# A graph network block's last stages in one VectorE-driven block: tanh with the statistics, scores as products, a search by four bits

## The diff under test

The tanh phase and both blocks of the choosing phase become one block, with all loops written out. Statistics of token block s-3 and their aggregate of s-4 are put between the tanh work of s and the add of s-2; TensorE turns block t+1 before it multiplies block t, and ScalarE copies t+1 before the tanh of t. The norm writes straight to `k.XN`, and the score is one VectorE product with `wr` (copied to all partitions) and its running sum; the turns, the copies and the thin products on TensorE are gone. The search takes eight digits: 15 candidates at once, one comparison of 15x49 elements to bf16, one reduction, one product over partitions, and five small steps. The add of `k.XN` to `k.X` moves behind the places, in 7 pieces of 7 blocks.

```diff
-def convolved(nc, k):
...
-                first(0, 0)
-                first(1, 1)
-                last(0, 0)
-                with dve.Fori(1, PAIRS, 1) as i:
-                    first(i * 2, 0)
-                    last(i * 2 - 1, 1)
-                    first(i * 2 + 1, 1)
-                    last(i * 2, 0)
...
+                turn(0)
+                for t in range(NB):
+                    if t + 1 < NB:
+                        turn(t + 1)
+                    project(t)
...
+                keep(0)
+                for t in range(NB):
+                    if t + 1 < NB:
+                        keep(t + 1)
+                    bend(t)
+                act.wait_ge(mv_ok, NB)
+                nc.scalar.activation(scale[:, :], meanvar[:, :, 1], ACT.Sqrt, bias=k.eps[:, 0:1]).then_inc(std_ok, 1)
...
-                    for c in range(DC):
-                        nc.tensor.matmul(ps_w[b][:, 0:1], tok.xnT[b][:, c, :], wr[:, c, :], start=(c == 0), stop=False)
-                    return nc.tensor.matmul(ps_w[b][:, 0:1], k.ones[0:1, :], br[:, :], start=False, stop=True)
...
-                with dve.Fori(0, BITS, 1) as i:
-                    loop_link = Chain(dve, chain, i * STEPS + 5)
-                    loop_link(v.tensor_tensor(cand[:, :], u[:, :], bit[:, :], ALU.bitwise_or))
-                    to_float(loop_link, cand)
-                    v.tensor_scalar(hit[:, :], score[:, :], least_f, 0.0, ALU.is_ge, ALU.add, accum_out=part[:, :]).then_inc(ready, 1)
-                    dve.wait_ge(counted, i + 1)
...
+                for s in range(NB + 4):
+                    if s < NB:
+                        wait_past(dve, turned, s - 1)
+                        sums(s)
+                    if 0 <= s - 3 < NB:
+                        statistics(s - 3)
+                    if s < NB:
+                        scaled(s)
+                    if 0 <= s - 2 < NB:
+                        joined(s - 2)
+                    if 0 <= s - 4 < NB:
+                        aggregate(s - 4)
...
+                def dot(t):
+                    dve.wait_ge(xn_ok, t + 1)
+                    wait_past(dve, dot_ok, t - 1)
+                    v.scalar_tensor_tensor(out=product[t % 2][:, :], in0=k.XN[:, t, :], scalar=1.0, in1=wr[:, :],
+                                           op0=ALU.mult, op1=ALU.mult, accum_out=score[:, t:t + 1]).then_inc(dot_ok, 1)
+
+                normed(0)
+                for t in range(NB):
+                    if t + 1 < NB:
+                        normed(t + 1)
+                    dot(t)
...
+                for d in range(DIGITS):
+                    link(v.tensor_tensor(cand[:, :], shifted[:, d, :], u[:, 0:1].to_broadcast([P, KINDS]), ALU.bitwise_or))
+                    to_float(least[:, :], cand[:, :], KINDS)
+                    link(v.tensor_tensor(hits[:, :, :], score[:, :].unsqueeze(1).to_broadcast(H3),
+                                         least[:, :].bitcast(F32).unsqueeze(2).to_broadcast(H3), ALU.is_ge))
+                    v.tensor_reduce(part[:, :], hits[:, :, :], AX.X, ALU.add).then_inc(ready, 1)
+                    dve.wait_ge(counted, d + 1)
+                    link(v.scalar_tensor_tensor(out=taken[:, :], in0=ps_c[:, 0:KINDS], scalar=float(TOPK), in1=digit[:, :],
+                                                op0=ALU.is_ge, op1=ALU.mult))
+                    link(v.tensor_reduce(largest[:, :], taken[:, :], AX.X, ALU.max))
+                    link(v.tensor_copy(largest_i[:, :], largest[:, :]))
+                    link(v.tensor_single_scalar(largest_i[:, :], largest_i[:, :], 28 - 4 * d, ALU.logical_shift_left))
+                    link(v.tensor_tensor(u[:, :], u[:, :], largest_i[:, :], ALU.bitwise_or))
...
                 v.tensor_copy(place[:, :], before[:, :]).then_inc(places_ok, 1)
+                for t in range(0, NB, 7):
+                    v.tensor_tensor(k.X[:, t:t + 7, :], k.X[:, t:t + 7, :], k.XN[:, t:t + 7, :], ALU.add)
```

More of the change, by code:

```diff
@@ L2263, in _, with choose @@
                 sp.wait_ge(stored, 32)
-def convolved(nc, k):
[L2268 to L2285, removed]
+def choose(nc, k):
+    DIGITS, KINDS = 8, 15
+    with Phase(nc, "choose") as ph:
+        w2, wr, br = ph.sb("w2", [GH + 1, D]), ph.sb("wr", [P, D]), ph.sb("br", [P, 1])
+        aT, a2 = [ph.sb(f"aT{b}", [GH + 1, P]) for b in range(2)], [ph.sb(f"a{b}", [P, GH]) for b in range(2)]
+        th, stats = [ph.sb(f"th{b}", [P, D]) for b in range(2)], [ph.sb(f"stats{b}", [P, 6]) for b in range(3)]
+        meanvar, scale, score = ph.sb("meanvar", [P, NB, 2]), ph.sb("scale", [P, NB]), ph.sb("score", [P, NB])
+        zero, product = ph.sb("zero", [P, D]), [ph.sb(f"product{b}", [P, D]) for b in range(2)]
+        digit, digit_i = ph.sb("digit", [P, KINDS]), ph.sb("digit_i", [P, KINDS], I32)
+        shifted = ph.sb("shifted", [P, DIGITS, KINDS], I32)
+        u, largest_i = ph.sb("u", [P, 1], I32), ph.sb("largest_i", [P, 1], I32)
+        cand, flip, least = (ph.sb(s, [P, KINDS], I32) for s in ("cand", "flip", "least"))
+        hits, part, taken, largest = ph.sb("hits", [P, KINDS, NB], BF16), ph.sb("part", [P, KINDS]), ph.sb("taken", [P, KINDS]), ph.sb("largest", [P, 1])
+        above, equal, before, tot, scan, chosen, a, c = (
+            ph.sb(s, [P, NB]) for s in ("above", "equal", "before", "tot", "scan", "chosen", "a", "c"))
+        room, place = ph.sb("room", [P, 1]), ph.sb("place", [P, NB], I32)
+        ps_t, ps_y = ([ph.ps(f"{s}{b}", [P, 512]) for b in range(2)] for s in ("ps_t", "ps_y"))
+        ps_c, ps_p, ps_n = (ph.ps(s, [P, 512]) for s in ("ps_c", "ps_p", "ps_n"))
+        loaded, zeroed, cleared, ones_ok = (ph.sem(s) for s in ("loaded", "zeroed", "cleared", "ones_ok"))
+        added, a_ok, turned, aT_ok, y_ok, th_ok, done = (
+            ph.sem(s) for s in ("added", "a_ok", "turned", "aT_ok", "y_ok", "th_ok", "done"))
+        stats_ok, mv_ok, std_ok, scale_ok, xn_ok, dot_ok = (
+            ph.sem(s) for s in ("stats_ok", "mv_ok", "std_ok", "scale_ok", "xn_ok", "dot_ok"))
+        chain, ready, counted, places_ok, spread = (ph.sem(s) for s in ("chain", "ready", "counted", "places_ok", "spread"))
@@ L2292, in _ @@
                 sp.dma_start(w2[GH:GH + 1, :], k.gcn_b2.rearrange("(a n) -> a n", a=1)).then_inc(loaded, 16)
[L2294 to L2309, removed]
-                first(0, 0)
-                first(1, 1)
-                last(0, 0)
-                with dve.Fori(1, PAIRS, 1) as i:
-                    first(i * 2, 0)
-                    last(i * 2 - 1, 1)
-                    first(i * 2 + 1, 1)
-                    last(i * 2, 0)
-                first(NB - 1, 0)
-                last(NB - 2, 1)
-                last(NB - 1, 0)
@@ L2323, in _ @@
[L2323 to L2349, removed]
@@ L2352, in choose @@
[L2352 to L2367, removed]
+                sp.dma_start(wr[:, :], k.wr.rearrange("d a -> (d a)").partition_broadcast(P)).then_inc(loaded, 16)
@@ L2368, in _ @@
+                sp.dma_start(br[:, :], k.br.partition_broadcast(P)).then_inc(loaded, 16)
                 sp.wait_ge(zeroed, 1)
@@ L2370, in _, with turn, project @@
                 sp.wait_ge(cleared, 16)
+            @block.tensor
+            def _(pe):
+                pe.wait_ge(loaded, 64)
+                pe.wait_ge(ones_ok, 2)
+                def turn(t):
+                    pe.wait_ge(a_ok, t + 1)
+                    wait_past(pe, aT_ok, t - 1)
+                    nc.tensor.transpose(ps_t[t % 2][0:GH, 0:P], a2[t % 2][:, :], k.ident[:, :]).then_inc(turned, 1)
+                def project(t):
+                    pe.wait_ge(aT_ok, t + 1)
+                    wait_past(pe, th_ok, t - 1)
+                    nc.tensor.matmul(ps_y[t % 2][:, 0:D], aT[t % 2][:, :], w2[:, :], start=True, stop=True).then_inc(y_ok, 1)
+                turn(0)
[4 more added lines that the diff above has]
+                for d in range(DIGITS):
+                    pe.wait_ge(ready, d + 1)
+                    nc.tensor.matmul(ps_c[:, 0:KINDS], k.ones[:, :], part[:, :], start=True, stop=True).then_inc(counted, 1)
+                pe.wait_ge(ready, DIGITS + 1)
+                nc.tensor.matmul(ps_c[:, 0:1], k.ones[:, :], part[:, 0:1], start=True, stop=True)
+                nc.tensor.matmul(ps_p[:, 0:NB], k.upper[:, :], equal[:, :], start=True, stop=True)
+                nc.tensor.matmul(ps_n[:, 0:NB], k.ones[:, :], equal[:, :], start=True, stop=True).then_inc(counted, 1)
+                pe.wait_ge(ready, DIGITS + 2)
+                nc.tensor.matmul(ps_p[:, 0:NB], k.upper[:, :], chosen[:, :], start=True, stop=True)
+                nc.tensor.matmul(ps_n[:, 0:NB], k.ones[:, :], chosen[:, :], start=True, stop=True).then_inc(counted, 1)
@@ new lines, in _, with keep, bend @@
+            @block.scalar
+            def _(act):
+                def keep(t):
+                    act.wait_ge(turned, t + 1)
+                    wait_past(act, y_ok, t - 1)
```

(99 more changed lines are left out.)

## The program it belongs to

```python
xn = _layernorm(x)
h  = relu(gcn_conv(xn, src, dst, W1, b1))            # 6250 x 64
x  = x + tanh(gcn_conv(h, src, dst, W2, b2)) + linear_attention(xn)
xn = _layernorm(x)                                   # 256 wide, no gain, no bias
weights = xn @ wr + br                               # one score per token
_, idx  = top_k(weights, 3125); sel_idx = idx[:3124]
y = (gelu(xn[sel_idx] @ w1 + b1) @ w2 + b2) * weights[sel_idx]
x = x + xn + zeros.at[sel_idx].set(y)
```

## Where the time went without the edit

| stage | us from the span's start | length, us | granted clock |
|---|---|---|---|
| tanh, 49 blocks | 6530.8 to 6635.2 | 104.4 | 0.50 |
| statistics and square root | 6636.0 to 6676.2 | 40.2 | 0.50 |
| norm and scores | 6676.2 to 6765.0 | 88.8 | 0.50 |
| search, 32 turns | 6766.5 to 6856.9 | 90.4 | 0.50 |
| ranks and places | 6857.0 to 6865.3 | 8.3 | 0.50 |
| rows scattered by GpSimd | from 6865.5 | 49 issues of 983 ns | 0.50 |
| feed-forward of the chosen | first eviction 6951.0, TensorE to about 7150 | | 0.94 to 1.00 |

### Its profile

One profiled execution on the slowest core, in us unless ns is written; L12 is line 12 of the kernel. 1 busy time (PEld: TensorE's weight loads), 2 busy tenths in 40 slices (PEclk: granted clock), 3 DMA queues, 4 the chain that ended last, 5 costly groups with the idle time before them and its releaser, 6 DMA issues. The chain is left out here.

```text
span 7227.1 us, 78608 instructions
## 1 busy us (share of the span) xinstructions
PE 3794.4 (53%) x18079; PEld 2658.6 (37%) x18079; DVE 3740.0 (52%) x10105; ACT 873.9 (12%) x2426; POOL 4626.9 (64%) x4365
## 2 busy tenths in 40 slices
PE   3465988836566656257980653333323333335555
PEld 1133543224444444244650343333323333332533
DVE  9997479987777777730129542222232222224501
ACT  0001310002222222121110310000000000002110
POOL 0584777887777777567776647777757777770022
PEclk9875998557777777658995865555555555555577
DMA  1000100013333334302221011111131111121023
GB/s 45 1 1 15 50 15 3 1 40 96 92 91 92 91 91 89 64 20 82 71 61 28 12 19 26 26 26 26 26 28 26 25 26 26 26 25 3 0 68 87
DMA packets 259596, 296.12 MB, mean 41 GB/s; under 512 B 122924, under 2 KB 192744, under 8 KB 259416
## 3 DMA queue, kind: packets, MB, share of 16 engines
q0 software_dynamic: 157216, 209.78, 14.7%
q1 hardware_dynamic: 102200, 84.17, 3.9%
HBM read 243.73 MB, written 49.92 MB: 41 GB/s over the span
## 5 line engine op out<-in xcount | busy, mean ns | idle before, releaser
L509 POOL DMA_INDIRECT sorted<-row,slot x1455 | 1688.8, 1161 | 874.1 <-issue 462.7
L1318 POOL DMA_INDIRECT conv_got<-gcn_table,conv_slot x1760 | 1707.5, 970 | 666.1 <-issue 535.9
L1345 PE MATMUL conv_ps_sum<-conv_got,conv_member 128*128 128x64 f32 x3520 | 863.7, 427 | 1447.6 <-DMA conv_got<-gcn_table,conv_slot 1445.5
L1345 PEld LDWEIGHTS conv_ps_sum<-conv_got,conv_member 128*128 128x128 f32 x3520 | 783.6, 328 | 1527.7 <-issue 1500.5
L1419 POOL DMA_INDIRECT attend_got<-hs,other x928 | 1028.8, 1109 | 347.9 <-issue 269.0
L1360 DVE TENSOR_TENSOR work<-work,conv_ps_sum 128x64 f32 x1760 | 383.6, 218 | 1644.3 <-PE conv_ps_sum L1345 1517.9
L1507 PE MATMUL attend_ps_sum<-attend_got,attend_memberF 128*128 128x264 f32 x1856 | 666.1, 520 | 453.7 <-DVE attend_got L1561 246.8
L1507 PEld LDWEIGHTS attend_ps_sum<-attend_got,attend_memberF 128*128 128x128 f32 x1856 | 449.6, 255 | 616.4 <-DVE attend_got L1561 525.3
L1333 ACT COPY conv_slot<-other 128x4 int32 (+1 forms) x440 | 84.2, 193 | 2199.6 <-DMA conv_got<-gcn_table,conv_slot 2120.8
L1337 DVE TENSOR_TENSOR conv_member<-ramp,local 128x512 f32<-128x512 f32 x440 | 312.1, 710 | 0.1
L1816 POOL DMA_INDIRECT chosen_rows<-work,choose_place x49 | 48.2, 983 | 368.2 <-DVEq L2412 353.6
(11 more groups left out here) (523 smaller groups left out, 6417.4 us busy)
## 6 DMA issues: line engine op xcount, KB each, us to landing
conv_got<-gcn_table,conv_slot POOLq DMA_INDIRECT x1760, 2.5
sorted<-row,slot POOLq DMA_INDIRECT x1455, 2.2
experts_w<-in_L_ffn_w SPq DMA_DIRECT2D x16, 1024.0 KB
attend_got<-hs,other POOLq DMA_INDIRECT x928
X<-in_x SPq DMA_DIRECT2D x2, 6144.0 KB
expert_rows<-route_zero SPq DMA_DIRECT2D x1, 7808.0 KB, 26.3
hs<-l_rows SPq DMA_DIRECT2D x48, 132.0 KB
experts_x<-expert_rows SPq DMA_DIRECT2D x16, 384.0 KB
```

What stands on the lines that cost most here:

```text
L509: pool.indirect_dma_start(out=k.graph[n].slots, out_offset=bass.IndirectOffsetOnAxis(ap=k.slot[n][:, c:c + 1], axis=0), in_=k.row[n][:, c: ...
L1318: pool.indirect_dma_start(out=self.got[b][:, j, :], out_offset=None, in_=self.table, in_offset=bass.IndirectOffsetOnAxis(ap=self.slot[b][: ...
L1345: last = self.nc.tensor.matmul(ps_sum[j][:, 0:self.width], self.member[b][:, j, :], self.got[b][:, j, :], start=True, stop=True)
```

## A guess before measuring

The prediction took the serial 334 us from convolution to scatter, bound by latency between engines, as all on the path. Its terms brought this to about 180 us, saving 154: 7106 us, between 7075 and 7140.

## On the chip

Change in run time: -2.4%.

The changed kernel takes 7087.63 us (median of 4 runs, 7086.35 to 7105.33) against 7264.18 us of the kernel before (4 runs, 7256.9 to 7271.57): a ratio of 0.9761, with a 95% interval of 0.9746 to 0.9777. It is 176.6 us faster; the prediction had 7106 us in a range of 7075 to 7140 us.

A forecast was written before the change was run, and what follows sets the result against it.

The forecast's parts named there:

- nothing overlaps between the end of the convolution and the scatter: From the convolution's end to the scatter, GpSimd and transfers idle until the places are ready; all 334 us lie on the path.
- tanh with statistics: Tanh and statistics loops: 1.75 us a block, 86 us; with drain, square root and reciprocal 91 us replacing 104.4 and 41.
- the scores: Norm and score stage: norm, product and accumulator read take 0.95 us a block, 47 us in place of 89.
- search and ranks: Choosing phase: search of eight digits at 4.15 us, 33 us in place of 90.4; ranks and set-up keep about 9 us.
- the moved adds: Adds behind the places: 13 us on VectorE beside 49 scatters, costing GpSimd at most 2 us.
- all stages bound by latency between engines: Convolution's end to scatter: stages limited by latency between engines, not one busy engine; tanh 104.4 us, TensorE's product busy 59.8.
- The way to a slower kernel: Written-out loops: some 460 VectorE instructions each wait 0.39 us for code, adding 179 us, to 7284 us; slower 0.02.

## Afterwards

### Why the prediction was right, and where its sizes were off

The prediction said that nothing overlaps between the end of the convolution and the scatter, so that every microsecond saved there is saved in the end. That held: the stretch from the convolution's end to the first eviction of the feed-forward fell from 420.2 to 244.0 us, by 176.2 us, and the kernel by 176.6 us (7264.18 to 7087.63 us). The main cause of the gain is that three stages of this serial stretch became shorter, each in its own way: tanh with the statistics gave 67.7 us, by shorter waits between the engines; the scores 55.9 us, by taking the work off a TensorE that filled the stage; the masking and search 57.5 us, mostly by 8 rounds in place of 32. The ranks gave 0.4 us, and the scatter took 5.3 us back.

The forecast of 7106 us was 18 us too high, within its range. Two of its terms, tanh with statistics and the scores, were too large by 27.4 us together. Against that, search and ranks took 0.6 us more than forecast, the moved adds cost 5.3 us that the sum left out, and the kernel before measured 4.4 us more than the 7259.75 us that the sum started from. That these errors partly cancel is luck.

**Tanh and statistics, put at 91 us, measured 77.7 us.** The mechanism was right, a round through VectorE, TensorE and ScalarE and not a busy engine (TensorE is busy 58.1 and VectorE 56.5 of the 77.7 us), but its length was put at 3.5 us for two blocks. The trace of the kernel after shows 2.92 us:

```profile
6602.64 0.24 DVE L2374 TENSOR_SCALAR choose_a<-choose_a,dinv 128x64 f32<-128x64 f32 x1
...
6602.93 0.42 PE L2313 MATMUL choose_ps_t<-ident,choose_a 128*64 128x128 f32 x1 [0.56 <-DVE choose_a L2374]
...
6603.15 1.08 PE L2318 MATMUL choose_ps_y<-choose_w,choose_aT 65*128 65x256 f32 x2
...
6604.26 0.38 ACT L2347 ACTIVATE choose_th<-choose_ps_y 128x256 f32<-128x256 f32 x1 [0.61 <-PE choose_ps_y L2318]
...
6604.68 0.43 DVE L2378 TENSOR_TENSOR X<-X,choose_th 128x256 f32<-128x256 f32 x1 [0.73 <-ACT choose_th L2347]
...
6605.56 0.24 DVE L2374 TENSOR_SCALAR choose_a<-choose_a,dinv 128x64 f32<-128x64 f32 x1
```

From the end of a scaled block (6602.88 us) through its turn, the product of the block before and its tanh to the add it takes 1.80 us, and from that add to the end of the second scaled block after it (6605.80 us) another 1.12 us.

Taking the statistics out of the loop again, all else as after, gave 90.4 us; giving TensorE, ScalarE and VectorE's add their old order on top of that gave 115.6 us (95.1 us tanh, 20.5 us statistics). So of the 67.7 us, 25.2 us come from the order (turn and copy one block ahead, the add one block later; these were not tried apart) and 12.7 us from the statistics in VectorE's waits. Some 30 us are left. Of these 9.3 us come from writing the tanh loop out (104.4 to 95.1 us in the old order), and some 20 us from the statistics, which fell from 40.2 to 20.5 us. There the loop is not the only difference. In the kernel before, the statistics of a block wait for the aggregate just in front of them:

```profile
6638.54 0.17 DVE L297 BATCH_NORM_AGGREGATE choose_mv<-choose_stats 128x2 f32<-128x6 f32 x1
6638.96 0.43 DVE L291 BATCH_NORM_STATS2 choose_stats<-X 128x6 f32 x1 [0.26 <-DVE choose_mv L297]
```

These waits sum to 11.9 us. That aggregate reads the buffer which the statistics write next, for there were two buffers; the changed kernel has three, and its statistics show no wait (0.0 us). So up to 11.9 us of these 20 us may belong to the third buffer and not to the loop; no run tells them apart. The prediction counted no gain from either: it named writing loops out only as a danger.

**Scores, put at 47 us, measured 32.9 us.** The term was the sum of the whole durations of norm, product and accumulator read. Here two VectorE instructions that do not wait for each other start closer than that. A stretch of VectorE's timeline of the kernel after:

```profile
6646.13 0.41 DVE L2407 TENSOR_SCALAR work<-X,choose_meanvar,choose_scale 128x256 f32<-128x256 f32 x1
6646.46 0.42 DVE L2413 SCALAR_TENSOR_TENSOR choose_product<-work,choose_wr 128x256 f32<-128x256 f32 x1
6646.80 0.08 DVE L2413 DVE_READ_ACCUMULATOR choose_product<-work,choose_wr 128x1 f32 x1
6646.80 0.41 DVE L2407 TENSOR_SCALAR work<-X,choose_meanvar,choose_scale 128x256 f32<-128x256 f32 x1
```

The product starts 0.33 us after a norm of 0.41 us started, the next norm 0.34 us after the product, and the accumulator's read costs no time of its own: 0.67 us a block instead of 0.95. The product also took 413 ns and not the 485 ns of the other instruction of its kind.

**The prediction called all stages bound by latency between engines, not by one busy engine; that was wrong for the scores.** TensorE was busy 87.7 of the 88.8 us. The forecast of this stage did not suffer, since its new length was summed from VectorE's instructions alone. Moving VectorE's add out of the old stage and nothing else left it at 88.2 us; taking the bias product off TensorE and nothing else brought it to 69.2 us. So what made this stage short is that TensorE's two turns, its thin products and the bias are gone from it; VectorE now fills it (32.86 of 32.90 us). The weight loads were busy 85.8 us of it, against 32.0 of the 104.4 us of tanh. The Trainium skill, on the page "Perfetto Trace Analysis" in the section "Identifying the Most-Contended Engine", says that TensorE's headroom is to be judged by its arithmetic rate or the busy share of its weight loads and not by the busy share of its products. For the weight loads the trace agrees, since 97% in the one stage and 31% in the other (85.8 / 88.8, 32.0 / 104.4) tell the two apart better than 99% and 72% of the products do.

**The search, put at 33 us, measured 33.5 us.** Both the terms and the sum were right: 0.93 us for the comparison, 0.92 us for the reduction, 0.70 us for the answer from TensorE. With the old 32 turns written out into the changed kernel the search took 79.5 us, so 46 us of its gain come from asking four bits at once and 11 us from the loop's own cost (2.83 to 2.48 us a turn).

**The adds beside the scatter, put at no more than 2 us, cost 5.3 us.** While the seven adds ran, from 6719.0 to 6732.6 us, GpSimd's issues took 1.63 us and not 0.97 us (the first of them 2.53 us, against 1.00 us before). GpSimd's timeline of the kernel after, around the end of the adds:

```profile
6729.87 1.63 POOL L1816 DMA_INDIRECT chosen_rows<-work,choose_place  x1 [0.30 <-issue]
6731.80 1.63 POOL L1816 DMA_INDIRECT chosen_rows<-work,choose_place  x1 [0.30 <-issue]
6733.74 0.97 POOL L1816 DMA_INDIRECT chosen_rows<-work,choose_place  x1 [0.30 <-issue]
```

With that add moved alone, in the old kernel, the scatter's stretch grew from 85.5 to 90.6 us, and its first seven issues were slowed in the same way. Moving the add still paid in the changed kernel, by an estimate from its own rows: before the search, 13.6 us of adds would stand on the path whole. No run placed them after the last scatter.

**The way to a slower kernel** was that every instruction written out would wait for its code as the first one of a loop turn waits, 0.39 us. The opposite held: the written-out statistics, products and search steps show next to no idle time (0.0 and 0.3 us over whole groups), and with the old 32 turns written out the 0.39 us at the start of a turn was gone.

### What to carry to other kernels

In a stretch where engines wait for one another in turn, first ask of each stage whether one engine is full (the score stage: TensorE's loads 97%) or a round trip is (tanh, search): the first wants work taken off that engine, the second wants fewer rounds, the next block started one ahead, and loops written out where a turn is short (the search lost 0.35 of its 2.83 us a turn that way). Look also for an instruction that waits for the one just in front of it to free a buffer. VectorE instructions that do not wait for each other are summed by the distance of their starts (0.33 and 0.34 us here), not by their durations (0.41 us). Work that is moved "behind" a stage of GpSimd issues is not free if VectorE then works on SBUF beside it: here 13.6 us of two-input adds cost 5.3 us.

### What the runs showed of the hardware that was not expected

- VectorE's adds of 128x1792 floats, both inputs in SBUF, slowed GpSimd's indirect issues from 0.97 to 1.63 us for as long as they ran. The issues then started 1.93 us apart, the adds (13.63 us for 7) 1.95 us apart: about one issue got through per add. The Trainium skill, on the page "SBUF — State Buffer" in the section "Who interferes with whom", says that VectorE and GpSimd share a pair of ports as an exclusive lock, and that a VectorE instruction with two SBUF inputs contends with a GpSimd instruction that reads SBUF; the step of one issue per add agrees with that. The section also reports a probe in which such an add did not stall DMA issues; here it did, by 0.66 us an issue. Which port was the cause was not tested apart.
- A loop's turn cost VectorE about 0.35 us in the search (2.83 against 2.48 us), and the tanh loop of two blocks a turn cost 9.3 us in all (104.4 against 95.1 us).
- The untouched gather of the convolution took 2290 us from first to last issue in one execution, 2335 us in another on the kernel after, and 2392 to 2402 us in four runs of variants that differ only behind it. So the ends of the kernels are compared here by stage and not by whole times.
